# Four unread TensorE products per token in a recurrent chain of fp32 products

### What is the reference?

```python
def _mlp(params, z):
    W0, W1, P0, P1 = params
    h = jax.nn.silu(z @ W0 + z @ P0)
    return h @ W1 + h @ P1

def loss_fn(params, kk, vv):
    return jnp.mean((_mlp(params, kk) - vv) ** 2)

def step(carry, xs):
    cp, cm = carry
    k_t, v_t, q_t, a_t, th_t, e_t = xs
    g = jax.vmap(jax.grad(loss_fn))(cp, k_t, v_t)
    nm = tree_map(lambda m, gg: m * s(e_t) - s(th_t) * gg, cm, g)     # momentum
    np_ = tree_map(lambda p, m: p * (1.0 - s(a_t)) + m, cp, nm)       # parameters
    out_t = jax.vmap(_mlp)(np_, q_t)
    return (np_, nm), out_t

_, ys = jax.lax.scan(step, (cur_p, cur_m), xs)
```

### What does the change do?

In each step, TensorE makes four more products of a 128 x 128 identity with columns of `s0_t`: 128 columns ahead of the wait for `dh` (not at the first token of a group), 128 columns ahead of the wait for `a_pad`, 384 columns ahead of the wait for `dp`, and 128 columns ahead of the wait for `dp_pad`. They go to the PSUM banks `ps_dp` and `ps_da`, at times when nothing in these is still to be read, and are overwritten unread.

```diff
+                def keep_busy(bank, n):
+
+                    mm(bank[:, 0:n], ident[:, :], s0_t[:, 0:2, :].rearrange("p b f -> p (b f)")[:, 0:n], start=True, stop=True)
+
                 def step(g, n):
...
+                    if n:
+                        keep_busy(ps_dp, 128)
                     for half, bank in enumerate(h_banks):
...
                             need(pe, dh_ready, g * 2 * L + (2 * n - 1 + half))
                             mm(bank[:, 0:B], dh[:, half * P:half * P + P], columns(gk[:, :], n), start=False, stop=True).then_inc(ht_psum, 1)
                     if n:
                         mm(ps_hr[:, 0:F], gk[:, :], dh[:, :], start=True, stop=True).then_inc(hr_psum, 1)
+                    keep_busy(ps_dp, 128)
                     for at, (half, (r, j, b)) in enumerate((h, image) for h in range(2) for image in images()):
                         if at % B == 0:
                             need(pe, a_pad_ready, 2 * q + (half + 1))
...
                     last.then_inc(pred_psum, 1)
+                    keep_busy(ps_da, 384)
                     need(pe, dp_ready, q + 1)
...
                     mm(ps_lr[0:C, P:P + B], dp[:, :], columns(ident[:, :], n), start=True, stop=True).then_inc(dpt_psum, 1)
+                    keep_busy(ps_da, 128)
                     need(pe, dp_pad_ready, q + 1)
```

### What did one profiled run look like?

How to read it: one execution, slowest core, us unless ns; L and a number is a source line. 1 busy time by engine, 2 the same in 40 slices (tenths; PEclk the granted TensorE clock), 3 DMA queues, 4 the chain that set the end, 5 groups by cost and what they waited for, 6 DMA issues and landing times. The chain is left out here.

```text
span 12432.1 us, 250572 instructions
## 1 busy us (share of the span) xinstructions
PE 11043.1 (89%) x85552; PEld 6751.7 (54%) x85552; DVE 6272.9 (50%) x17573; ACT 3884.4 (31%) x7109; POOL 3225.3 (26%) x5969
## 2 busy tenths in 40 slices
PE   7999999878888888588878878878886999999999
PEld 5666666545555555355555555555553444444444
DVE  7888888666666666423232233232232444444444
ACT  4555555445555555211111111111111222222222
POOL 5655665444555555200000001000000000000000
PEclk9999999989999999677767778776777999999999
DMA  0000000000000000000000000000000000000000
GB/s 8 12 12 12 12 12 12 15 10 16 15 14 16 15 15 15 11 2 2 2 2 2 2 2 2 2 2 2 2 2 8 9 8 9 8 8 9 8 9 8
DMA packets 324837, 104.15 MB, mean 8 GB/s; under 512 B 301143, under 2 KB 324379, under 8 KB 324379
## 3 DMA queue, kind: packets, MB, share of 16 engines
q1 hardware_dynamic: 323708, 96.32, 3.3%
q10 hardware_dynamic: 672, 0.80, 0.0%
HBM read 57.60 MB, written 65.14 MB: 10 GB/s over the span
## 5 line engine op out<-in xcount | busy, mean ns | idle before, releaser
L642 POOL TENSOR_SCALAR k_rows<-kt,head_mask 64x196 f32<-64x196 f32 x3840 | 1700.6, 461 | 1289.3 <-ACT kt L520 1254.3
L1686 PE MATMUL e_bank<-e_xt,e_w 128*128 128x512 f32 x3136 | 1603.3, 641 | 0.0
L567 DVE TENSOR_REDUCE row_max<-bank 128x8 f32<-128x392 f32 x1024 | 576.3, 563 | 973.8 <-PE bank L446 962.2
L530 ACT COPY probs_t<-bank 128x512 f32<-128x512 f32 x1024 | 600.5, 586 | 1409.8 <-PE bank L457 1385.8
L446 PE MATMUL bank<-k_rows,q_rows 128*64 128x392 f32 x3840 | 1001.4, 548 | 5.0 <-POOL k_rows L642 4.6
L1686 PEld LDWEIGHTS e_bank<-e_xt,e_w 128*128 128x128 f32 x3136 | 558.8, 196 | 788.6 <-issue 786.4
L1734 DVE TENSOR_SCALAR e_hid<-e_bank 128x512 f32<-128x512 f32 x784 | 538.3, 690 | 780.2 <-PE e_bank L1686 762.2
L470 PE MATMUL bank<-v_blk,probs_t 128*64 128x18 f32 x16384 | 923.6, 214 | 1.7 <-DVE oa L593 1.7
L470 PEld LDWEIGHTS bank<-v_blk,probs_t 128*64 128x64 f32 x16384 | 821.6, 137 | 168.7 <-issue 160.1
L1705 PE MATMUL e_bank<-e_hid,e_w 128*64 128x512 f32 x3136 | 871.0, 634 | 0.0
L1732 ACT ACTIVATE e_hid<-e_bank 128x512 f32<-128x512 f32 x784 | 468.2, 597 | 1275.5 <-PE e_bank L1686 1275.5
(11 more groups left out here) (361 smaller groups left out, 18503.6 us busy)
## 6 DMA issues: line engine op xcount, KB each, us to landing
first<-xo SPq DMA_DIRECT2D x256, 49.0 KB
xa<-shifted_in SPq DMA_DIRECT2D x256, 49.0 KB
second<-xo SPq DMA_DIRECT2D x256, 49.0 KB
e_xg<-x_tokens SPq DMA_DIRECT2D x98, 128.0 KB, 2.2
out<-e_res SPq DMA_DIRECT2D x98, 128.0 KB, 2.0
x_tokens<-second SPq DMA_DIRECT2D x112, 85.8 KB
shifted_in<-first SPq DMA_DIRECT2D x112, 36.8 KB
shifted_in<-first SPq DMA_DIRECT2D x16, 224.0 KB
```

The source lines that it names most:

```text
L530: nc.scalar.copy(probs_t[:, p % 2, :, :].rearrange("p a b -> p (a b)"), ps_pt[p % 2][:, :]).then_inc(pt_ready, 1)
L567: nc.vector.tensor_reduce(row_max[:, p % 2, :], s, AX.X, ALU.max).then_inc(max_ready, 1)
L642: i = nc.gpsimd.tensor_scalar(rows_of(group)[0:C, u, windows, h, :], src_k, head_mask[:, h:h + 1], 1.0, ALU.mult, ALU.mult)
L1686: nc.tensor.matmul(ps_h[n % 4][:, :], w1[:, e, half * P:(half + 1) * P], xt[:, u, :], start=True, stop=True).then_inc(h_psum, 1)
```

### What were the times without the change?

| what | value |
|---|---|
| time, median of 3 runs | 12368.74 us (12239.68 to 12396.24) |
| profiled execution, its own time | 12433.77 us |
| its span | 12432.1 us |
| mean granted TensorE clock of the execution | 0.881 |
| TensorE busy, whole span | 11043.1 us (89%) |
| VectorE busy, whole span | 6272.9 us (50%) |
| 6500 to 7500 us (fast weights): TensorE busy, clock | 834.84 us of 1000, 0.78 |
| 0 to 5000 us (attention): clock | 0.95 |
| 9000 to 12432 us (experts): clock | 0.93 |
| L1092 for `dp_pad`, records in all | 7168 (32 a step) |

### Faster or slower?

New time over old: 0.9602, so faster.

| | before | after |
|---|---|---|
| time, median | 12382.49 us (12239.68 to 12471.85, 4 runs) | 11844.89 us (11839.08 to 11846.06, 4 runs) |
| span of the profiled execution | 12432.1 us | 11836.6 us |
| mean granted clock, profiled execution | 0.881 | 0.943 |
| TensorE busy in the span | 11043.1 us | 10724.6 us |
| matmul records | 85552 | 87288 |

The ratio is 0.9602, with a 95% interval of 0.9521 to 0.9683: faster by 4.0%. It goes by the means of the fast runs and leaves out the longest run of before, 12471.85 us, as a slow one. The medians of all runs lie 537.6 us apart, the two profiled spans 595.5 us. TensorE does more products and is busy for less time.

What follows compares the result with a forecast made beforehand. It took the 224 token steps, a TensorE chain paced by the granted clock, as the bound; 1.4 + 1.0 + 1.4 - 0.6 gave 3.2 us a step, over 200 steps 640 us, hence 11,720 us, range 11,560 to 12,250.

Steps and rivals of the forecast that it cites:

- That the clock falls behind the wait for `dp` and sets the pace: Fast-weights token steps: granted clock sets the pace, 1.00 while TensorE waits 0.90 us for dp, 0.50 in products that follow.
- That all steps were slow: Fast-weights stage: a token step takes 13.65 us; 200 of the 224 were counted for the gain.
- What a slow step gains: In each counted token step, products at the higher clock save 1.4 + 1.0 + 1.4 - 0.6 us, net 3.2 us.
- first 1.4 us: Two halves of the hidden gradient in a token step: an estimated gain of 1.4 us.
- second 1.4 us: First part of L1144 and short products L1130 and L1156: an estimated gain of 1.4 us a step.
- What the four products cost: At the waits: 384 columns fit dp's 0.90 us, 128 nearly fit dp_pad's 0.29 us, two others some 0.3 us each.
- The sum: Over the fast-weights stage: 3.2 us less a step, 200 steps counted, 640 us.
- The way to the other side: Token steps: the clock falls as before, short products around the wait for dh being thin; chance 0.12 of slower.

### Why was the prediction right, and where it was off?

**The main cause.** The change is faster because TensorE's granted clock holds at 1.00 through the token steps, where before it fell to 0.50 behind the wait for `dp`, the error that VectorE computes in each step. In the kernel before the clock fell in 148 of 224 token steps, each time within 1.1 us behind the start of the product that this wait releases; after the change it fell in none. In the middle of the stage (6500 to 7500 us) it rose from 0.78 to 0.95, and the interval between steps went from 12.24 us in the mean to 9.73 (2398.3 and 1906.6 us over 196 intervals). One of the four products is enough: with only the 384 columns ahead of the wait for `dp`, the kernel took 11844.65 us, the same as with all four (11844.89), and the clock fell in no step. An instruction alone in that place is not enough: with 16 columns in that same product, and the three others left out, it took 12644.97 us, and 176 of 196 steps took over 13 us. The three others without it win a part: 12015.26 us.

**That the clock falls behind the wait for `dp` and sets the pace.** Right as to the place, in all 148 steps in which it fell; but of the other 76, 55 held 1.00 through the same wait and 21 stood at 0.50 ahead of it already. With that wait left empty and the three small products kept, the clock still fell right behind it, in 63 steps. In the trace of before the clock went back and forth between 1.00 and 0.50 in steps that show idle stretches of only 0.90 and 0.29 us, but steps with the same stretches also ran at 1.00 throughout. What in the wait brings it down is not shown.

**That all steps were slow.** This step failed. The prediction took one slow step of 13.65 us for all and counted 200 such steps. In that very trace only 117 of 196 intervals were over 13 us; 31 lay between and 48 were at 9.41 us, the clock at 1.00. A row of one group was taken for the stage, although its clock, 0.62 in the mean, stood apart from the 0.78 of the stage's middle.

**What a slow step gains.** Under-sized: 3.2 us were expected, and a step of 13.65 us became one of 9.73, 3.9 us less. The sum was 1.4 + 1.0 + 1.4 - 0.6 us. Its first 1.4 us, an estimate for the two halves of the hidden gradient, no run shows; they gave 1.7 us (twice 1.94 to 1.07). The product behind them gave 0.52 us (1.22 to 0.70), and L1132 the same (1.20 to 0.68), as expected. No row stood behind the second 1.4 us; the rows of a slow step and of a step after the change show 2.15 to 1.30 us for the first part of L1144, 1.01 to 0.62 for L1130 and 0.61 to 0.39 for L1156, 1.5 us in all.

**What the four products cost.** Over-sized: the two in which little idle time was seen, ahead of the waits for `dh` and `a_pad`, were put at 0.3 us each. A step at a clock of 1.00 went from 9.41 to 9.69 us with all four, 0.28 us in all. The 384 columns took 0.91 us in a 0.90 us wait and cost nothing: with them alone the step is 9.41 us again.

**The sum.** 640 us was forecast, and the medians lie 537.6 us apart, the profiled spans 595.5; the profiled execution of before, 12433.77 us, was some 51 us longer than the median of its runs. The 117 slow intervals gave 3.92 us each, 459 us; the 31 between, 11.27 us in the mean, gave 48; the 48 of 9.41 us lost 15: 492 us in the steps. Some 99 us came from the two ends of the groups, which the forecast had left out of its sum. So too many slow steps were set off by too small a gain for each and by a term that was missing: that the total came within some 100 us is in part luck.

**The way to the other side.** The 0.12 for slower stood for a clock that falls as before, because the short products around the wait for `dh` are thin. It doesn't: with no added product there and only the 384 columns kept, no step took over 13 us, and 179 of 196 took 9.41 to 9.55.

**What was narrower in the explanation than in the chip.** The columns need not stand in the idle stretch to do something. With the 384 moved to a place where TensorE doesn't wait, and the three small products kept, the clock fell in 30 steps of 224, against 63 with the three alone and none with the 384 in the wait. Most steps took 10.34 us, and the kernel 12027.91 us, no less than with the three alone. In the idle stretch the 384 columns cost nothing (9.41 us a step with them alone, 9.41 in the fast steps of before). The 384 columns alone in the other place were not tried.

**Still open.** All four products with 16 columns each took 12091.76 us, while a single one took 12644.97: the clock fell in 57 steps and in 186, and with four it came back after one or two steps. Why these do that is not settled; the number of columns alone does not tell it. And with the single product of 16 columns 0.57 us of the wait stayed idle: whether the 384 work by their columns or by filling the wait to its end is not told apart by the runs with one product.

### What carries over to other kernels?

Where a chain of short products shows two granted clocks, find the wait behind which the clock falls and try unread columns in it, as many as the wait has room for (here 0.91 us of them in 0.90 us); one product of 16 columns there was no help here (12644.97 us). Before pricing such a change, count how many of the steps are slow: take every start of one instruction from the trace, not one step. And judge a filler, a product whose result nobody reads, by its effect alone and in company: here three of the four could go.

### What did the runs show of the hardware that was not expected?

- In the kernel before the same step, with the same 0.90 us wait, ran at two speeds within one execution: 9.41 us and, repeating itself with the clock rising and falling at the same places, 13.65 us. A group that had once fallen to 13.65 us did not recover before its end.
- A single product of 128 x 128 weights with 16 columns in the wait kept TensorE busy for 0.40 us by the rows, and the clock fell no less for it (186 of 224 steps, 148 in the trace without it). The busy share did not show the clock either: in 28 us of steps of 13.65 us TensorE was busy for 25.62 us, in 28 us of steps of 9.41 us for 23.92.
- The kernel before scattered by 232 us over four runs, the changed one by 7. That the number of slow groups differs from run to run would explain it; only one execution of before was traced. Six more runs of it agree with that: the longer the run, the lower its mean granted clock, from 0.881 at 12433.54 us to 0.873 at 12521.33 us.
